# Masking the query heads with one GpSimd product in place of four ScalarE copies

**Profiler page.** How to read it: one execution, slowest core, us unless ns; L and a number is a source line. 1 busy time by engine, 2 the same in 40 slices (tenths; PEclk the granted TensorE clock), 3 DMA queues, 4 the chain that set the end, 5 groups by cost and what they waited for, 6 DMA issues and landing times. The chain is left out here.

```text
span 2208.2 us, 43977 instructions
## 1 busy us (share of the span) xinstructions
PE 2125.9 (96%) x17252; PEld 1840.0 (83%) x17252; DVE 1626.9 (74%) x2818; ACT 866.9 (39%) x1805; POOL 96.5 (4%) x162
## 2 busy tenths in 40 slices
PE   4999999999999999999999999679999999999998
PEld 4888888888888988888889888558888888888886
DVE  4777777777777777776777777477878787788865
ACT  4554555455454554554545455342111111111111
POOL 0000000000000000000000000000000000000000
PEclk9999999999999999999999999879999999999999
DMA  5344444534434445345344444433000100010000
GB/s 163 102 113 105 124 106 122 136 94 116 131 94 123 104 122 132 98 120 136 93 118 105 122 124 104 109 103 95 29 28 28 43 28 28 28 39 33 24 20 29
DMA packets 124012, 197.24 MB, mean 89 GB/s; under 512 B 29776, under 2 KB 72272, under 8 KB 121280
## 3 DMA queue, kind: packets, MB, share of 16 engines
q1 hardware_dynamic: 123840, 194.86, 32.6%
HBM read 75.67 MB, written 23.33 MB: 45 GB/s over the span
## 5 line engine op out<-in xcount | busy, mean ns | idle before, releaser
L692 DVE TENSOR_REDUCE row_max<-max_bank 128x1 f32<-128x376 f32 (+1 forms) x896 | 450.7, 537 | 186.9 <-PE max_bank L523 186.5
L602 ACT ACTIVATE probs<-score_bank 125x448 f32<-125x448 f32 x768 | 399.5, 541 | 292.6 <-PE score_bank L537 289.8
L475 PE MATMUL proj_bank<-attention_operands 128*128 128x376 f32 (+1 forms) x1536 | 290.3, 338 | 24.5 <-DVE attention_operands L734 18.9
L497 PE MATMUL proj_bank<-attention_operands 128*128 128x256 f32 x2304 | 305.6, 283 | 6.1 <-DVE wo_lo L811 6.1
L537 PE MATMUL score_bank<-qstack,kstack 103*128 103x224 f32 x1536 | 301.0, 282 | 1.5 <-DVE qstack L703 1.3
L497 PEld LDWEIGHTS proj_bank<-attention_operands 128*128 128x128 f32 x2304 | 289.9, 190 | 6.4 <-DVE wo_lo L811 6.4
L537 PEld LDWEIGHTS score_bank<-qstack,kstack 103*128 103x128 f32 x1536 | 256.9, 192 | 37.8 <-issue 35.9
L475 PEld LDWEIGHTS proj_bank<-attention_operands 128*128 128x128 f32 x1536 | 264.1, 191 | 26.0 <-issue 18.9
L1231 ACT ACTIVATE f_act_gate<-gate_bank 128x512 f32<-128x512 f32 (+1 forms) x84 | 47.2, 562 | 504.4 <-PE up_bank L1181 504.4
L1181 PE MATMUL gate_bank<-gate_up,early 128*128 128x512 f32 (+1 forms) x1008 | 233.7, 381 | 1.5 <-PEq L1352 1.5
L1181 PE MATMUL up_bank<-gate_up,early 128*128 128x512 f32 (+1 forms) x1008 | 228.8, 376 | 0.0
(11 more groups left out here) (126 smaller groups left out, 2773.5 us busy)
## 6 DMA issues: line engine op xcount, KB each, us to landing
ctx_raw<-in_ctx SPq DMA_DIRECT2D x16, 1500.0 KB, 7.7
kstack<-k_low SPq DMA_DIRECT2D x256, 93.8 KB, 2.2
kstack<-early SPq DMA_DIRECT2D x256, 93.8 KB, 2.2
kstack<-k_high SPq DMA_DIRECT2D x256, 93.8 KB, 2.2
qstack<-early SPq DMA_DIRECT2D x384, 28.0 KB, 1.9
qstack<-q_part SPq DMA_DIRECT2D x384, 28.0 KB, 1.8
ffn_quant<-fw_share SPq DMA_DIRECT2D x48, 176.0 KB, 2.1
xn<-in_x SPq DMA_DIRECT2D x16, 448.0 KB, 9.9
```

The costliest lines, as they stand in the source:

```text
L475: last = nc.tensor.matmul(out[:, 0:hi - lo], w_hi_lo[W_K][ws][:, c, g * P:(g + 1) * P], ctx_part[cs][:, c, lo:hi], start=(n == 0), stop=(n ...
L497: last = nc.tensor.matmul(out[:, 0:256], ctx_part[cs][:, c, kt * KW:kt * KW + P], w_hi_lo[W_V][ws][:, c, half * 256:(half + 1) * 256], sta ...
L602: nc.scalar.activation(probs[p][:, j, :, :], score_bank[j % 2][0:KW, 0:2 * SQ].rearrange("p (k q) -> p k q", k=2), ACT.Exp, scale=float(DK ...
L692: nc.vector.tensor_reduce(row_max[:, m, kh:kh + 1], mbank[:, 0:KSPLIT[kh + 1] - KSPLIT[kh]], AX.X, ALU.max).then_inc(max_reduced, 1)
```

**Starting point.**

- time, median of 3 runs: 2207.53 us (2206.53 to 2209.99)
- time of the profiled execution: 2209.99 us
- its span: 2208.2 us
- TensorE (PE) busy: 2125.9 us, 96%
- VectorE (DVE) busy: 1626.9 us, 74%
- ScalarE (ACT) busy: 866.9 us, 39%
- GpSimd (POOL) busy: 96.5 us, 4%

**Computes.**

```python
def attention(q, k, v):          # q: layernorm(x), k = v: ctx_1024
    qh = proj(q, Wq, bq)         # B, 16 heads, 224, 32
    kh = proj(k, Wk, bk)         # B, 16 heads, 750, 32
    vh = proj(v, Wv, bv)
    scores = jnp.einsum('bhqd,bhkd->bhqk', qh, kh) / math.sqrt(D_K)
    attn = jax.nn.softmax(scores, axis=-1)
    out = jnp.einsum('bhqk,bhkd->bhqd', attn, vh)
    return concat(out) @ Wo.T + bo

def ffn(x):
    h = silu(fp4_linear(x, w_gate)) * fp4_linear(x, w_up)
    return fp4_linear(h, w_down)

x = x + attention(layernorm(x), ctx_1024, ctx_1024)
x = x + ffn(layernorm(x))
```

**Modification.** ScalarE's four copies per head group into the diagonal blocks of `q_masked` (32 x 224 each) become one GpSimd product: the high part of `q`, repeated for the four heads, times a 128 x 4 matrix of zeros and ones, repeated over the 224 queries. It writes all 128 x 896 elements of `q_masked`. The matrix is made by VectorE at the start, in place of the zeros in both buffers. In the table the four places of the copies (0.3 to 2.4 units after `q`) become one (0.05 after `q`). The semaphore `masked` counts one per group instead of four.

```diff
-        add((at["q"] + 0.3, at["q"] + 1.0, at["q"] + 1.7, at["q"] + 2.4), *[("mask_q", g + 2, j) for j in range(HG)])
+        add(at["q"] + 0.05, ("mask_q", g + 2))
...
-    units += [("xt_lo", 0, 1), ("need_w", 1), ("k_lo", 0, 1), ("q", 0), *[("mask_q", 0, j) for j in range(HG)], ("q_lo", 0)]
+    units += [("xt_lo", 0, 1), ("need_w", 1), ("k_lo", 0, 1), ("q", 0), ("mask_q", 0), ("q_lo", 0)]
...
-    units += [("q", 1), *[("mask_q", 1, j) for j in range(HG)], ("k_lo", 1, 1)] + m[6:8] + [("q_lo", 1), ("split_w", 3), ("need_w", 3)]
+    units += [("q", 1), ("mask_q", 1), ("k_lo", 1, 1)] + m[6:8] + [("q_lo", 1), ("split_w", 3), ("need_w", 3)]
...
+    head_mask = sb("head_mask", [P, HG])
...
-                        reached(pe, masked, HG * count(b, "q", t))
+                        reached(pe, masked, count(b, "q", t))
...
-                elif kind == "mask_q":
-                    act.wait_ge(hi_done["q"], count(b, "q", t))
-                    if u[2] == 0:
-                        reached(act, made["max"], count(b, "max", t - 2, 2 * MT - 1))
-                    rows = slice(u[2] * DK, (u[2] + 1) * DK)
-                    nc.scalar.activation(q_masked[t % 2][rows, u[2], :], q_part[t % 2][0][rows, :].bitcast(F32),
-                                         ACT.Copy).then_inc(masked, 1)
...
-        act.wait_ge(masks_zeroed, 2)
...
-        for q in q_masked:
-            nc.vector.memset(q[:, :, :].bitcast(F32), 0.0).then_inc(masks_zeroed, 1)
+        nc.vector.memset(head_mask[:, :], 0.0).then_inc(head_mask_made, 1)
+        dve.wait_ge(head_mask_made, 1)
+        for j in range(HG):
+            nc.vector.memset(head_mask[j * DK:(j + 1) * DK, j:j + 1], 1.0).then_inc(head_mask_made, 1)
...
+                elif kind == "mask_q":
+                    pool.wait_ge(hi_done["q"], count(b, "q", t))
+                    reached(pool, made["max"], count(b, "max", t - 2, 2 * MT - 1))
+                    nc.gpsimd.tensor_tensor(q_masked[t % 2][:, :, :],
+                                            q_part[t % 2][0][:, :].unsqueeze(1).to_broadcast([P, HG, SQ]),
+                                            head_mask[:, :].unsqueeze(2).to_broadcast([P, HG, SQ]), ALU.mult)\
+                        .then_inc(masked, 1)
...
+        pool.wait_ge(head_mask_made, 1 + HG)
```

More of the change, by code:

```diff
@@ L380, in attention @@
     neg_zeroed = sem("neg_max_zeroed")
-    masks_zeroed = sem("masks_zeroed")
+    head_mask_made = sem("head_mask_made")
     masked = sem("q_masked")
```

**Effect.** Change in run time: +0.93%.

The changed kernel takes 2228.2 us in the median, against 2208.7 us for the kernel before in the same job: the ratio, taken over all the runs and not from the two medians, is 1.0093, with a 95% interval of 1.0073 to 1.0113. It is slower, and the time lies above the predicted range of 2199 to 2212 us.

A forecast was written before the change was run, and what follows sets the result against it. The prediction took TensorE to bound the stretch where the change acts (busy 1356.19 of 1380.00 us). With 0 there and +0.9 - 1.8 - 1.6 = -2.5 us at the start, it forecast 2205 us, range 2199 to 2212.

The forecast's parts named there:

- The main stretch: From 60 to 1440 us: ScalarE's copies are not on the path there, so the change should give 0.
- the estimated 146 us of products: GpSimd's new work: products of 128x896 at an estimated 2.3 us each, on an engine busy 70.98 of 1380 us.
- The strongest way to the other side: GpSimd's products hold up VectorE, 0.15 us reaching TensorE in each of 64 groups: +10 us, 2215 us; slower had chance 0.15.
- The start: Before the main stretch: a longer wait for the first masks, two shorter waits behind them; +0.9 - 1.8 - 1.6 = -2.5 us.
- the two waits that shrink: At the start, weight-split copies begin 1.6 us earlier, shortening TensorE's waits on a row maximum and the last split: -1.8, -1.6 us.
- the first wait for masks: At the start, TensorE's 2.29 us wait grows about 0.9 us: one 2.3 us product replaces four copies of 1.63 us.

**Why the prediction was wrong.**

**The main cause.** A GpSimd product that writes 128x896 elements of SBUF, the on-chip memory where its operands lie too, stops some of VectorE's operations almost until its end. In each of 15 batch elements a product met such an operation twice: a `tensor_scalar` on `xn` went from 0.5 to 1.6 us, and one on 22 elements (the scales of the weights' quantization) from 0.17 to 1.39 us. Right behind them on VectorE stand the low part of `q` and the row maxima, whose banks TensorE needs back. Every time TensorE stood still, for about 0.5 and 1.0 us. With those two products started later, and nothing else changed, the kernel took 2205.1 us instead of 2228.2 (0.9985 of the time before, in place of 1.0093), and nothing was lost any more between the first head group and the last. With only the one that meets `xn` later it took 2219.6 us. With the product added to the kernel before, its copies kept, into a tile that nobody reads, it took 2238.4 us against 2207.7.

The Trainium skill, "SBUF — State Buffer", section "Who interferes with whom", states this as a rule: VectorE and GpSimd share a pair of ports; a VectorE `tensor_scalar` in a two-port mode needs it, and so does an operation with two operands in SBUF beside a GpSimd instruction that reads SBUF; whoever starts first keeps it for the whole instruction while the other fully blocks. The trace agrees closely: the product starts 0.34 us ahead of the operation on `xn`, runs its usual 1.68 us, and the operation ends 0.28 us behind it. The 22-element operation ended 0.03 us behind its product and takes 0.17 us alone, so it was let through about 0.14 us before the product's recorded end. An operation with one operand in PSUM neither was held (0.45 us) nor held the product (1.68 us).

**The main stretch, from 60 to 1440 us, should give 0.** This step failed: that stretch lost 22.4 us between the first head group and the last. The step looked at what the change takes from ScalarE, and that part was right: with neither copies nor products after the start, the groups of the main stretch came only 2.5 us earlier from the first to the last. What was left unpriced in this step is what the new work does to a third engine, VectorE, to which the change gives no work in that stretch. GpSimd's idleness (70.98 of 1380 us busy) was read as room for the estimated 146 us of products; it says nothing about whom GpSimd stops.

**The strongest way to the other side was the true one, at under half its price.** It named GpSimd's products holding up VectorE's operations, with 0.15 us in each of 64 groups, 10 us, and 2215 us; a slower kernel had a chance of 0.15. Measured were 22.4 us between the first group and the last, in two stalls per batch element, of about 0.5 and 1.0 us. The price was a guess spread evenly over all groups; the stalls come from two fixed meetings in the table of places, which sets the order of every engine's list. The two could have been found ahead: in the slot of group 1 the second normalization of `xn` stands at 8.36, just behind `q` at 8.06 and ahead of its low part at 8.5, and in the slot of group 3 the second step of the quantization stands at 4.27, beside `q` at 4.22. The kernel before even showed a hold, where its GpSimd add met an operation with two operands in on-chip memory (start, us):

```profile
578.53 2.80 POOL L848 TENSOR_TENSOR res<-res,bo_rows 112x512 f32<-112x512 f32 x2 [46.36 <-DMA res<-in_x]
...
578.59 1.61 DVE L982 TENSOR_TENSOR fw_share<-fw_share,fw_scale 128x352 f32<-128x352 f32 x1
```

That operation's median is 0.525 us and its shortest 0.517. One instruction of a group at three times the median, while GpSimd works, was the sign.

**The start: -2.5 us predicted, -5.5 us with the two products moved, -6.7 us in the changed kernel,** measured where the shift rows of the first head group are copied. The direction was right, and so were the two waits that shrink. A product takes 1.68 us, not the estimated 2.3, so the first wait for masks grew from 2.29 to 2.39 us and not by 0.9; the prediction's own figures, 2.3 in place of 1.63 us, give 0.7. TensorE's wait of 1.81 us on a row maximum went, as predicted, and that on the last weight split fell from 6.10 to 4.30 us, by 1.8 where 1.6 were predicted. Not foreseen was TensorE's clock. Behind its wait for that row maximum the kernel before ran its next 12 matmuls at a lower clock, in 3.12 us. With the two products moved they took 2.22 us, and another 12 later took 1.64 instead of 2.52 us. The granted clock of 36 to 42 us was 0.72 before and 1.00 with the products moved, where 1.00 is the level of 2.4 GHz. Sum by that run: +0.1 - 1.8 - 1.8 - 1.2 - 0.9 = -5.6 us, against -5.5 measured (-1.2 holds the 12 matmuls and two row-maximum matmuls behind them, 0.83 to 0.50 us). That the shorter waits kept the clock up is likely but not shown: in the run without products, which has the same shorter waits, the clock fell at another place and 12 matmuls took 3.47 us there, and the start still gained 5.9 us. In the changed kernel the first projection began at 18.16 instead of 18.89 us, behind the loads, which gives 0.7 us more. With the two products moved it began at 18.73 us, so this is most likely the loads of that one execution and not the change. The rest of its 1.2 us over the run with the products moved is mostly a gain of 1.5 us in 12 matmuls ahead of the first masks (2.33 against 3.82 us) less a loss of 1.1 us in 12 behind the last weight split (2.77 against 1.64 us, with a granted clock of 0.57 against 0.79 from 42 to 50 us).

**The two terms side by side.** The start gave 6.7 us and the main stretch took 22.4: +15.7 us at the last group, +16.8 us in the spans of the two profiled executions, +19.5 us in the medians of all.

**What to carry to other kernels.**

Work that moves to an idle GpSimd is priced by what VectorE does while it runs: list VectorE's operations that read and write SBUF only (`tensor_scalar`, or two such operands), look which of them fall beside the new instruction in the order of the lists, and ask what critical work stands behind each. If there are such meetings, a semaphore that starts the GpSimd instruction just after the sensitive operation removes the cost: here 23 us, for two waits. In a profile a hold shows as a longer duration of the held instruction, not as idle time, so compare a group's mean with its median and its longest.

**What the runs showed of the hardware.**

- The row maxima, which read PSUM, ran beside a product at their usual time: two that began 0.11 us behind a product took 1.01 us.
- The rate of GpSimd's `tensor_tensor` differed by its operands: 1.30 us for 512 elements of two full tensors (2.55 ns each), 1.68 us for 896 elements with both operands repeated (1.88 ns each). Why was not tested.
- VectorE can delay the product too. One that started at 508.14 us, 0.10 us behind a VectorE operation on `heads` and `o_part`, took 1.88 us instead of 1.68, and that operation its usual 0.44:

```profile
508.04 0.44 DVE L742 SCALAR_TENSOR_TENSOR o_part<-heads,biases,o_part 128x224 fp32r<-128x224 f32 x1
...
508.14 1.88 POOL L843 TENSOR_TENSOR early<-early,head_mask 128x896 fp32r<-128x896 f32 x1 [12.58 <-ACT early L615]
```

- TensorE's idle time understates a stall. In the changed kernel its matmuls waited 9.8 and 5.7 us for the two, but its weight loads 19.8 and 8.5 us, against 5.4 and 0 before (all from 62 to 1425 us): 22.9 us more, close to the 22.4 us that were lost. Weight loads run ahead of the matmuls, and the matmul ends are modelled.
